# Softmax row sums by chunk behind four tiles' products, instead of 32 small products in one place

**Trace summary.** One profiled execution on the slowest core, in us unless ns is written; L12 is line 12 of the kernel. 1 busy time (PEld: TensorE's weight loads), 2 busy tenths in 40 slices (PEclk: granted clock), 3 DMA queues, 4 the chain that ended last, 5 costly groups with the idle time before them and its releaser, 6 DMA issues.

```text
span 1257.0 us, 19975 instructions
## 1 busy us (share of the span) xinstructions
PE 1210.9 (96%) x7275; PEld 1064.8 (85%) x7275; DVE 882.4 (70%) x1643; ACT 684.1 (54%) x1105; POOL 250.9 (20%) x244
## 2 busy tenths in 40 slices
PE   5999999999999999999999999998999999999996
PEld 3788778887877887788778799998999999999996
DVE  6587754767876566687567783645878888887884
ACT  5676633337665343666453232334767777776772
POOL 3531024400000441000036300064112112112121
PEclk8999989999999999999999997998999999999999
DMA  4200058000001000000121000044677777877764
GB/s 137 93 1 1 1 106 155 1 1 1 1 1 35 1 1 1 1 1 1 68 71 64 1 1 1 1 152 168 200 216 226 234 229 227 238 224 236 239 175 143
DMA packets 61998, 114.75 MB, mean 91 GB/s; under 512 B 5709, under 2 KB 39886, under 8 KB 61902
## 3 DMA queue, kind: packets, MB, share of 16 engines
q1 hardware_dynamic: 53758, 104.26, 27.1%
q0 software_dynamic: 7008, 9.21, 4.0%
q10 hardware_dynamic: 1136, 0.02, 0.0%
HBM read 95.02 MB, written 18.45 MB: 90 GB/s over the span
## 4 chain that ended last, share of the span: by engine, by line
PE 80%; DVE 7%; ACT 5%; issue 3%; DMA 2%; POOL 2%; DVEq 1%; SPq 0%; POOLq 0%; ACTq 0%
PE quad L108 25%; PE quad L109 24%; PE quad L110 24%; POOL expert_in L2182 1%; DVE ring_lo L1115 1%; PE quad L851 1%; ACT E L977 1%; PE quad L867 1%; ACT E L983 1%; DVE racc L1125 1%; ACT ring_hi L972 1%; PE quad L1702 1%; DMA x_rows<-in_x 1%; DMA routed<-y_rows,target 1%; DMA routed_here<-routed 1%
## 5 line engine op out<-in xcount | busy, mean ns | idle before, releaser
L1852 ACT ACTIVATE act_g<-quad 128x256 f32<-128x256 f32 x216 | 83.0, 385 | 177.0 <-PE quad L110 174.9
L1920 DVE TENSOR_TENSOR hid<-act_g,quad 128x256 f32<-128x256 f32 x216 | 90.6, 420 | 88.8 <-PE quad L110 84.7
L108 PE MATMUL quad<-h_hi,a_hi 128*128 128x256 f32 x480 | 139.9, 291 | 5.8 <-DVE a_lo L1368 5.4
L109 PE MATMUL quad<-h_hi,a_lo 128*128 128x256 f32 x480 | 138.0, 288 | 0.0
L110 PE MATMUL quad<-h_lo,a_hi 128*128 128x256 f32 x480 | 137.8, 287 | 0.0
L108 PE MATMUL quad<-ring_hi,v_hi 128*128 128x512 f32 (+1 forms) x312 | 126.6, 406 | 4.4 <-DVE ring_lo L1115 3.3
L2175 POOL DMA_INDIRECT routed<-y_rows,target x38 | 64.8, 1704 | 310.3 <-ACT y_rows L1835 305.4
L1115 DVE TENSOR_TENSOR ring_lo<-E,ring_hi 128x512 fp32r<-128x512 f32 (+1 forms) x156 | 108.2, 733 | 26.0 <-ACT ring_hi L972 25.7
L108 PE MATMUL quad<-h_hi,k_hi 128*128 128x512 f32 (+1 forms) x312 | 124.4, 399 | 0.7 <-DVE mx L1095 0.7
L977 ACT ACTIVATE E<-E,neg_max,key_rstd 128x2048 f32<-128x2048 f32 (+1 forms) x39 | 81.9, 2100 | 78.5 <-DVE neg_max L1104 78.5
L109 PE MATMUL quad<-ring_hi,v_lo 128*128 128x512 f32 (+1 forms) x312 | 123.5, 396 | 0.0
(11 more groups left out here) (287 smaller groups left out, 3346.6 us busy)
## 6 DMA issues: line engine op xcount, KB each, us to landing
w_raw<-in_w SPq DMA_DIRECT2D x138, 512.0 KB, 4.7
expert_in<-zeros SPq DMA_DIRECT2D x2, 2451.0 KB, 25.6
ex_rows<-expert_in SPq DMA_DIRECT2D x16, 258.0 KB, 4.7
racc<-rinv SPq DMA_DIRECT2D x12, 256.0 KB, 3.8
a_raw<-in_w SPq DMA_DIRECT2D x6, 512.0 KB, 4.7
x_rows<-in_x SPq DMA_DIRECT2D x4, 512.0 KB, 9.2
routed<-zeros SPq DMA_DIRECT2D x2, 1024.0 KB, 18.2
routed_here<-routed SPq DMA_DIRECT2D x4, 512.0 KB, 5.5
```

The source lines that it names most:

```text
L108: nc.tensor.matmul(dst, w_hi, m_hi, start=start, stop=False)
L109: nc.tensor.matmul(dst, w_lo, m_hi, start=False, stop=False)
L1852: nc.scalar.activation(act_g[:, k % HIDDEN], gates[:, k % 2, :], ACT.Silu).then_inc(act_done, 1)
L1920: nc.vector.tensor_tensor(hid[:, k % HIDDEN], act_g[:, k % HIDDEN], gates[:, 2 + k % 2, :], ALU.mult).then_inc(hid_done, 1)
```

**Starting point.**

- time, median of 3 runs: 1260.37 us (1256.46 to 1262.2)
- profiled execution: time, span: 1258.77 us, 1257.0 us
- TensorE products busy: 1210.9 us (96%)
- TensorE weight loads busy: 1064.8 us (85%)
- VectorE busy: 882.4 us (70%)
- ScalarE busy: 684.1 us (54%)
- GpSimd busy: 250.9 us (20%)
- mean granted TensorE clock: 0.979
- chain that ended last: TensorE 80%, VectorE 7%, ScalarE 5%

**Computes.**

```python
scores = jnp.einsum('bkd,bmd->bkm', q_proj, k_proj) * SCALE
attn = jax.nn.softmax(scores, axis=-2)                              # over the slots
attn = attn / (jnp.sum(attn, axis=-1, keepdims=True) + EPS)         # row sums over the keys
updates = jnp.einsum('bkm,bmd->bkd', attn, v_proj)
slots = gru_cell(updates, slots, gru_wih, gru_whh, gru_bih, gru_bhh)
```

**Patch.**

`row_sums` takes a chunk and makes the sums of its four tiles of slots. In iteration 0 it is called behind tiles 6 to 9 of chunk 2 (before: all behind tile 7), in the others behind tiles 4 to 7 (before: tile 5). The reciprocals, their turn and their copy, the second fold of iteration 0, and the first updates (`u_sums`, `u_high`) move later by one to three tiles.

```diff
--- before.py
+++ after.py
@@ -859,11 +859,12 @@
             nc.tensor.matmul(quad0[:, NORM_BANK[c], :], ones[:], n_diag[:].rearrange("p a b -> p (a b)"),
                              start=True, stop=True).then_inc(nspread_pe, 1)
 
-        def row_sums(it):
+        def row_sums(c, it):
+
             pe.wait_ge(racc_done, it * MT + MT)
             pe.wait_ge(drained, it * 2 * MT + 2 * MT)
-            for i in range(NT):
-                c, k = i // TPC, i % TPC
+            for i in range(c * TPC, (c + 1) * TPC):
+                k = i % TPC
                 ins = nc.tensor.matmul(quad0[:, 2, i:i + 1], racc[:, c % 2, c // 2, k * P:(k + 1) * P],
                                        ones[:, 0:1], start=True, stop=True)
             ins.then_inc(rs_pe, 1)
@@ -947,13 +948,13 @@
                     prep.turn_wv(pe)
                 if it == 0 and t == 5:
                     prep.fold_gates(pe, 0)
-                if t == (5 if it else 7):
+                if t in (range(4, 8) if it else range(6, 10)):
                     if it == 0:
                         pe.wait_ge(prep.fold_lo, DH)
-                    row_sums(it)
-                if t == (7 if it else 8):
+                    row_sums(t - (4 if it else 6), it)
+                if t == (9 if it else 10):
                     turn_rinv(it)
-                if it == 0 and t == 10:
+                if it == 0 and t == 11:
                     prep.fold_gates(pe, 1)
             pe.wait_ge(rinv_turned, it + 1)
             if it == 0:
@@ -1043,7 +1044,7 @@
                     prep.take_wv(act)
                 if it == 0 and t == 8:
                     prep.high_gates(act, 0)
-                if t == (8 if it else 11):
+                if t == (11 if it else 12):
                     rinv_copy(it)
                 if it == 0 and t == LAST:
                     prep.high_gates(act, 1)
@@ -1051,7 +1052,7 @@
                     shared.high(act, (t - 9) // 2)
             for t in range(MT):
                 high_part(t, 3, it)
-                if t in (3, 6):
+                if t in (4, 7):
                     u_high(t // 6, it)
                 if it == FINAL and t in (5, 9):
                     shared.high(act, 2 + t // 9)
@@ -1125,7 +1126,7 @@
                 nc.vector.tensor_tensor(racc[0:r], racc[0:r], tile_of(t, r), ALU.add).then_inc(racc_done, 1)
 
         def rinv(it):
-            dve.wait_ge(rs_pe, it + 1)
+            dve.wait_ge(rs_pe, NC * (it + 1))
             nc.vector.tensor_scalar(rsum[:], quad0[:, 2, 0:NT], EPS_ATTN, None, ALU.add)
             dve.drain()
             nc.vector.reciprocal(rinv_col[:], rsum[:]).then_inc(rinv_known, 1)
@@ -1232,7 +1233,7 @@
                 low_part(t, 2, it)
                 if it == 0 and t == 8:
                     prep.low_gates(dve, 0)
-                if t == (6 if it else 10):
+                if t == (9 if it else 11):
                     rinv(it)
                 if it == 0 and t == LAST:
                     prep.low_gates(dve, 1)
@@ -1240,8 +1241,8 @@
                     shared.low(dve, (t - 10) // 2)
             for t in range(MT):
                 low_part(t, 3, it)
-                if t in (0, 3, 7):
-                    u_sums((0, 3, 7).index(t), it)
+                if t in (2, 4, 8):
+                    u_sums((2, 4, 8).index(t), it)
                 if it == FINAL and t in (6, 10):
                     shared.low(dve, 2 + t // 10)
             for q in range(GRU):
```

**Outcome.** Run time stayed within half a per cent, down by 0.46%.

The changed kernel takes 1253.38 us, median of 20 executions (1251.32 to 1260.74). The old one, executed beside it, takes 1261.18 us, median of 20 (1256.46 to 1263.83). The ratio, taken over all executions and not from the two medians, which lie 7.8 us apart, is 0.9954, with a 95% interval of 0.9939 to 0.9968: 5.8 us less, 4.0 to 7.7. A later comparison of the same two kernels gave 0.9976 (0.9957 to 0.9994), 3.0 us less.

A forecast was written before the change was run, and what follows sets the result against it. TensorE sets the pace in chunk 2, so only its own time and waits count. 4.8 + 2.0 - 2.2 - 0.9 = 3.7 us off 1260.37 us gives 1256.7 us; predicted 1256.5 us, range 1252 to 1261 us.

The forecast's parts named there:

- Bursts of eight should mostly keep the clock: 4.8 us come back: Products of chunk 2, iterations 0 and 2: groups of eight with 1.37 us wide work between recover 3.1 and 1.7 us.
- Waits in iterations 1 and 2: 2.0 us gained: Chunk 2: first sums fill the 0.4 us ring_lo wait ahead of tile 5; later reciprocals remove most of 1.2 us.
- Iteration 0 gives back 2.2 us: Chunk 2: 1.5 us idle for wih_lo behind tile 6, plus 0.7 us because the second fold has less time for copies.
- Nine more changes between small and wide products cost 0.1 us each: TensorE, chunk 2: switching between small and wide products nine more times costs about 0.1 us each, 0.9 us in all.
- The later first updates had slack: At the first updates, moved later: there is slack, as the ring is full when the reciprocals land; no size given.
- The way to the other side: Wait and thinner stretches halve the clock about five tiles in two iterations, near 1268 us; slower by over 0.5%: chance 0.07.

**Why the prediction was right, and which terms were off.**

**The main cause.** The gain is TensorE's clock. The old kernel made 32 small products (one column each) in a row, three times; the changed one makes four groups of eight with a tile's six wide products between them. Over 42 executions of the old and 32 of the changed kernel, span times granted clock is the same, 1231.8 and 1231.9 us, while the time lost at less than full clock fell from 26.5 to 22.3 us. The loss fell where the change acts: in the stretches from the last addition into `racc` to the first product of the gates, three profiles of kernels with rows of 32 lost 5.1 us each, and three with groups of eight lost 0, 3.4 and 0 us, while outside the stretches both kinds lost 18.8 us in the mean. The waits gained and the waits added nearly cancel. With the 32 products put back in one row and all else left as changed, the kernel took 1260.7 us, no faster than the old one (ratio 1.0019, 0.9997 to 1.0041); its profile lost 4.7 us in these stretches against the changed kernel's, and another 4.3 us among the experts, which that edit does not touch. With each sum made twice, the same products took 1283.3 us in rows of 64 and 1268.8 us in groups of 16; of the 13.2 us between their profiles 7.9 us lie in the stretches, all in iterations 1 and 2.

**"Bursts of eight should mostly keep the clock: 4.8 us come back."** Right, in kind and size. Where the profiles before had a granted clock of 0.66, 1.00 and 0.81 over 9 us at the sums of the three iterations, those after have 1.00 three times. The forecast took the 1.00 of iteration 1 from 386 to 395 us, a window that ends before the row does at 396.14 us; over 392 to 401 us the clock was 1.00 too, so the sum stands. By half of the time at half clock, 5.1 us came back, and 4.2 us by the mean of all executions. One profile of the old kernel was little to forecast from, and it happened to be typical: two other kernels with rows of 32 lost 5.1 us at their rows too, though not in the same iterations. Counted over the profiles, the clock fell to half behind 7 of 9 rows of 32 and all 3 rows of 64, but in 1 of 9 iterations with groups of eight (in one of the nine the last two groups stand together) and 1 of 3 with groups of 16. The Trainium skill, "TensorE: Matmul & The Clock Gate", section "What's actually happening", says that "the default state is throttled, and activity releases the throttle". These traces agree only in part: the clock fell at the long rows of small products and came back among the wide ones behind them, but TensorE was not idle at the rows by the profile, which shows 8.93 of 9.00 us busy around the old row of iteration 0.

**"Waits in iterations 1 and 2: 2.0 us gained."** Right. Without the clock's part the stretches of these two iterations are 1.0 and 1.2 us shorter. With the later reciprocals alone, the waits for `ring_lo` there fell from 2.5 to 1.6 us; sums behind tile 4, which fill the wait for the `racc` addition, took them to 1.0 us, in one row as well as in groups. The later reciprocals alone gave no measurable gain, 1258.0 us (ratio 0.9991, 0.9972 to 1.001).

**"Iteration 0 gives back 2.2 us."** Right in place, a little small. TensorE now waits 1.43 us for `wih_lo` (the low part of the folded GRU weights) ahead of the first sums (1.5 predicted) and 1.15 us ahead of chunk 3 behind the second fold (0.7 predicted); the stretch grew by 2.7 us apart from the clock. Moving the groups one tile later and the fold back took the stretch from 43.80 to 41.04 us and the kernel to 1250.0 us (ratio 0.9919, 0.9904 to 0.9934). So the change as made costs 2.8 us that it need not.

**"Nine more changes between small and wide products cost 0.1 us each."** This term was wrong. Four groups of eight take 4 x 0.81 = 3.24 us from their first small product to the next wide one; the row of 32 took 396.14 - 392.65 = 3.49 us. In the one row of 32 that kept its clock with everything else as in the changed kernel, the stretch was 36.42 us, the same as with groups. No cost shows, where 0.9 us were forecast.

**The sum.** 3.7 us were predicted: 4.8 + 2.0 - 2.2 - 0.9. The profiled pair gives 5.1 + 2.2 - 2.7 - 0, about 4.7 us with rounding. The 1.0 us missing in the forecast is the 0.9 us for the changes; that iteration 0 was priced 0.5 us too low was made good by 0.3 us more of clock and 0.2 us more of waits, which is luck. The first comparison measured 5.8 us (4.0 to 7.7), the second 3.0 us (0.8 to 5.4), and the means of all executions differ by 4.1 us. So 3.7 us is just under the first interval and inside the second. The clock that is lost elsewhere varies by more than the gain: outside the three stretches, where the change does nothing, six profiles lost from 15.4 to 22.2 us, and the router's small products alone 8.5 us in the old kernel and 3.4 us in the changed one. The forecast range of 1252 to 1261 us reached up to the old kernel's own 1261.2 us, so it is the terms that bear the forecast out, and not the time alone. The later first updates had slack, as predicted: none of TensorE's waits from 140 to 700 us in the changed kernel grew over the old one's but the two of iteration 0.

**The way to the other side** was that the wait and the thinner stretches would keep the clock at half for longer. It came once in nine iterations with groups of eight: in one of two profiles of the changed kernel, iteration 0, the only one with a wait ahead of the groups, lost the clock and took 46.96 us, 2.4 us more than before. The slowest of its 32 executions took 1262.1 us, not the 1268 us of that forecast. With the waits taken away the clock held there in the one profile taken. Whether the wait itself makes the clock fall, or its fall merely coincided, is not settled by so few profiles: over all eight of the study, iteration 0 lost the clock in four of the five with a wait of 1.4 us ahead of its sums, and in two of the three without.

**What to carry to other kernels.**

Don't count small products by their busy time alone: look at the granted clock behind them, and put wide products between groups of them when the row is long. Where several executions differ, compare span times clock and span times (1 - clock) separately; it tells in one line whether a change moved work and waits or the clock. When a consumer is moved ahead to split it up, move it no further than the last of its inputs, and leave what follows it time to be hidden: here sums one tile too early and a fold one tile too late made waits of 1.43 and 1.15 us, where the whole change gained some 4 us.

**What the runs showed of the hardware.**

- At full clock the small products take 0.11 to 0.12 us each in a row (3.63 us for 32). In the row of 64 that stood mostly at half clock they took 12.82 / 64 = 0.20 us each. In iteration 1 of the same kernel the row of 64 took 9.01 us: the granted clock was 1.00 up to 409 us and 0.50 from there to 413 us, so it fell while the row ran and slowed the rest of it.
- The fall does not follow every row: 2 of 9 rows of 32 kept the clock. With the row put back early it came about 1 us behind the row in iteration 1, and not at all in iteration 2 of the same execution.
- The changed kernel's 20 executions run from 1251.3 to 1260.7 us with mean clocks from 0.987 to 0.977; span times (1 - clock) goes from 16.3 to 29.0 us among them and span times clock only from 1229.9 to 1234.7 us, so most of the spread of one and the same program is the clock.
